# The chunk's gate and up computed once per pair of experts, in matmuls of 416 columns

### Which function is being tuned?

```python
def _moe(x2d, Wg, Wu, Wd, cw):
    g = jnp.einsum('th,ehi->eti', x2d, Wg)
    u = jnp.einsum('th,ehi->eti', x2d, Wu)
    a = jax.nn.silu(g) * u * cw.T[:, :, None]
    return jnp.einsum('eti,eih->th', a, Wd)
...
w, sel = _routing(x, gate_w)          # top 4 of 32
cw_large = jnp.zeros((T, NUM_EXPERTS), x.dtype).at[rows, sel].add(w)
cw_small = jnp.zeros((T, NUM_CHUNK), x.dtype).at[rows, sel // GROUP].add(w)
large = _moe(x, Wg, Wu, Wd, cw_large)
small = _moe(x, cWg, cWu, cWd, cw_small)
return (large + SMALL_SCALE * small).reshape(B, S, H)
```

### What does the change do?

The rows of the two experts of a pair lie side by side in one tile (`xT`, 2 x 208 columns). The chunk's gate and up leave `gate_up` and become `pair_gate_up`, run once in the step of the pair's first expert, with 416 columns and one bank each for gate and up (the second half of `pair`, and `vl`, which the experts did not use). SiLU, product and split of the chunk's part are done once per pair in tiles of 416 columns, after the first expert's own; `down` reads the half of its expert from `aTc`. Cut to its core (counters of the semaphores and the zeroing of pads are left out where they only follow):

```diff
-        xT = [[sb(f"xT_{part}{n}", [P, NC, CAP], F32R) for part in ("hi", "lo")] for n in range(2)]
-        aT = [[sb(f"aT_{part}{n}", [P, 3, 2 * P], F32R) for part in ("hi", "lo")] for n in range(2)]
+        xT = [sb(f"xT_{part}", [P, NC, 2, CAP], F32R) for part in ("hi", "lo")]
+        aT = [[sb(f"aT_{part}{n}", [P, 2, 2 * P], F32R) for part in ("hi", "lo")] for n in range(2)]
+        aTc = [[sb(f"aTc_{part}{n}", [P, 2, 2 * P], F32R) for part in ("hi", "lo")] for n in range(2)]
         xg = [ctx_sb[:, n, 0:2, :] for n in range(2)]
         y_sb = [ctx_sb[:, n, 2:4, :] for n in range(2)]
-        act_g = sp_sb[:, :, :].rearrange("p h k -> p (h k)")[:, 0:3 * CAP].rearrange("p (k n) -> p k n", k=3)
-        act_a = probs_buf[:, H * S:H * S + 3 * CAP].rearrange("p (k n) -> p k n", k=3)
+        act_g = probs_buf[:, 0:4 * CAP].rearrange("p (k n) -> p k n", k=4)
+        act_a = probs_buf[:, H * S:H * S + 4 * CAP].rearrange("p (k n) -> p k n", k=4)
...
+        rows_ps = tpair[:, :, :].rearrange("p a b -> p (a b)").rearrange("p (c n) -> p c n", c=NC)
         g_bank = [xb, pair[:, 0, :], pair[:, 1, :]]
+        pair_bank = [pair[:, 1, 0:2 * CAP], vl[:, 0:2 * CAP]]
         y_bank = [qo, ko]
...
-                w, cw, xs = gu[x.par], cgu[x.pair_par], xT[x.par]
+                w = gu[x.par]
 
                 parts = [[lambda p, c, s=s: w[p][:, c, s * P:(s + 1) * P] for s in range(2)],
-                         [lambda p, c: w[p][:, c, 2 * P:3 * P]],
-                         [lambda p, c, s=s: cw[p][:, s, c, :] for s in range(2)]]
+                         [lambda p, c: w[p][:, c, 2 * P:3 * P]]]
                 for j, group in enumerate(parts):
-                    pe.wait_ge(sg["mul_done"], x.e * 3 + (j + 1 + 3 * CREDIT - 3))
+                    pe.wait_ge(sg["mul_done"], x.e * 2 + (j + 1 + 2 * CREDIT - 2))
                     for s, lhsT in enumerate(group):
                         dst = g_bank[j][:, s * CAP:(s + 1) * CAP]
                         for c in range(NC):
                             for n, (pw, px) in enumerate(PARTS):
-                                last = nc.tensor.matmul(dst, lhsT(pw, c), xs[px][:, c, :],
+                                last = nc.tensor.matmul(dst, lhsT(pw, c), xT[px][:, c, x.par, :],
                                                         start=(c == 0 and n == 0), stop=(c == NC - 1 and n == 2))
                     last.then_inc(sg["gu_done"], 1)
 
+            def pair_gate_up(x):
+
+                pe.wait_ge(sg["xlo_done"], x.e + 2 + CREDIT)
+                pe.wait_ge(sg["pair_mul_done"], x.half + CREDIT)
+                cw = cgu[x.pair_par]
+                for s in range(2):
+                    for c in range(NC):
+                        for n, (pw, px) in enumerate(PARTS):
+                            last = nc.tensor.matmul(pair_bank[s], cw[pw][:, s, c, :],
+                                                    xT[px][:, c, :, :].rearrange("p a n -> p (a n)"),
+                                                    start=(c == 0 and n == 0), stop=(c == NC - 1 and n == 2))
+                last.then_inc(sg["pair_gu_done"], 1)
+
             def down(x):
                 pe.wait_ge(sg["alo_done"], x.e + 1 + CREDIT)
+                pe.wait_ge(sg["pair_alo_done"], x.half + 1 + CREDIT)
...
-                a, w, cw = aT[x.par], dn[x.par], cdn[x.pair_par]
+                a, w, ac, cw = aT[x.par], dn[x.par], aTc[x.pair_par], cdn[x.pair_par]
...
-                terms += [(a[pa][:, 2, tokens], cw[pw][:, :]) for pa, pw in PARTS]
+                terms += [(ac[pa][:, x.par, tokens], cw[pw][:, :]) for pa, pw in PARTS]
...
                 gate_up(x)
+                if x.first_of_pair:
+                    pair_gate_up(x)
                 if x.ahead(-1) is not None:
                     down(x.ahead(-1))
...
+                act.wait_ge(sg["gu_done"], (x.e - 1 + CREDIT) * 2)
+                act.wait_ge(sg["pair_gu_done"], x.half + CREDIT)
+                copy(xT[0][:, :, x.par, :], rows_ps[:, :, 0:CAP]).then_inc(sg["xhi_done"], 1)
...
-                act.wait_ge(sg["gu_done"], (x.e + CREDIT) * 3 + 1)
-                act.wait_ge(sg["mul_done"], (x.e + CREDIT) * 3)
+                act.wait_ge(sg["gu_done"], (x.e + CREDIT) * 2 + 1)
+                act.wait_ge(sg["mul_done"], (x.e + CREDIT) * 2)
                 silu_large(CAP).then_inc(sg["silu_done"], 1)
-                act.wait_ge(sg["gu_done"], (x.e + CREDIT) * 3 + 3)
-                nc.scalar.activation(act_g[:, 2, :], g_bank[2][:, 0:CAP], ACT.Silu).then_inc(sg["silu_done"], 1)
+
+            def pair_silu(x):
+                act.wait_ge(sg["pair_gu_done"], x.half + 1 + CREDIT)
+                act.wait_ge(sg["pair_mul_done"], x.half + CREDIT)
+                nc.scalar.activation(act_g[:, 2:4, :].rearrange("p k n -> p (k n)"), pair_bank[0],
+                                     ACT.Silu).then_inc(sg["pair_silu_done"], 1)
...
-                act.wait_ge(sg["mul_done"], (x.e + CREDIT) * 3 + 3)
-                copy(aT[x.par][0][:, :, 0:CAP], act_a).then_inc(sg["ahi_done"], 1)
+                act.wait_ge(sg["mul_done"], (x.e + CREDIT) * 2 + 2)
+                copy(aT[x.par][0][:, :, 0:CAP], act_a[:, 0:2, :]).then_inc(sg["ahi_done"], 1)
+
+            def pair_a_hi(x):
+                act.wait_ge(sg["pair_mul_done"], x.half + 1 + CREDIT)
+                copy(aTc[x.pair_par][0][:, :, 0:CAP], act_a[:, 2:4, :]).then_inc(sg["pair_ahi_done"], 1)
...
                 silu(x)
                 d_hi(x)
                 a_hi(x)
+                if x.first_of_pair:
+                    pair_silu(x)
+                    pair_a_hi(x)
                 if x.ahead(-1) is not None:
                     y_out(x.ahead(-1))
...
-                lo(xT[x.par], tpair[:, :, 0:2 * CAP], lambda t: t[:, :, :].rearrange(
-                    "p (a c) n -> p a (c n)", a=2)).then_inc(sg["xlo_done"], 1)
+                lo(xT, rows_ps[:, :, 0:CAP], lambda t: t[:, :, x.par, :]).then_inc(sg["xlo_done"], 1)
...
+            def pair_multiply(x):
+                dve.wait_ge(sg["pair_alo_done"], x.half + CREDIT)
+                dve.wait_ge(sg["pair_silu_done"], x.half + 1 + CREDIT)
+                v.scalar_tensor_tensor(out=act_a[:, 2:4, :].rearrange("p k n -> p (k n)"),
+                                       in0=act_g[:, 2:4, :].rearrange("p k n -> p (k n)"), scalar=SMALL_SCALE,
+                                       in1=pair_bank[1], op0=ALU.mult, op1=ALU.mult).then_inc(sg["pair_mul_done"], 1)
...
-                lo(aT[x.par], act_a[:, 0:3:2, :], lambda t: t[:, 0:3:2, 0:CAP]).then_inc(sg["alo_done"], 1)
+                lo(aT[x.par], act_a[:, 0, :], lambda t: t[:, 0, 0:CAP]).then_inc(sg["alo_done"], 1)
+
+            def pair_a_lo(x):
+                dve.wait_ge(sg["pair_ahi_done"], x.half + 1 + CREDIT)
+                lo(aTc[x.pair_par], act_a[:, 2:4, :], lambda t: t[:, :, 0:CAP]).then_inc(sg["pair_alo_done"], 1)
...
                 multiply(x)
                 d_lo(x)
                 a_lo(x)
+                if x.first_of_pair:
+                    pair_multiply(x)
+                    pair_a_lo(x)
                 if x.ahead(-1) is not None:
                     y_out(x.ahead(-1))
```

More of the change, by code:

```diff
@@ L224, in perceiver_moe @@
         cdn = [[sb(f"cdn_{part}{n}", [P, D], F32R) for part in ("hi", "lo")] for n in range(2)]
-        xT = [[sb(f"xT_{part}{n}", [P, NC, CAP], F32R) for part in ("hi", "lo")] for n in range(2)]
-        aT = [[sb(f"aT_{part}{n}", [P, 3, 2 * P], F32R) for part in ("hi", "lo")] for n in range(2)]
+        xT = [sb(f"xT_{part}", [P, NC, 2, CAP], F32R) for part in ("hi", "lo")]
+        aT = [[sb(f"aT_{part}{n}", [P, 2, 2 * P], F32R) for part in ("hi", "lo")] for n in range(2)]
+        aTc = [[sb(f"aTc_{part}{n}", [P, 2, 2 * P], F32R) for part in ("hi", "lo")] for n in range(2)]
         xg = [ctx_sb[:, n, 0:2, :] for n in range(2)]
         y_sb = [ctx_sb[:, n, 2:4, :] for n in range(2)]
-        act_g = sp_sb[:, :, :].rearrange("p h k -> p (h k)")[:, 0:3 * CAP].rearrange("p (k n) -> p k n", k=3)
-        act_a = probs_buf[:, H * S:H * S + 3 * CAP].rearrange("p (k n) -> p k n", k=3)
+        act_g = probs_buf[:, 0:4 * CAP].rearrange("p (k n) -> p k n", k=4)
+        act_a = probs_buf[:, H * S:H * S + 4 * CAP].rearrange("p (k n) -> p k n", k=4)
         idx = [sb(f"idx{n}", [P, 2, 2], I32) for n in range(4)]
         back = [sb(f"back{n}", [P, 2, 2], I32) for n in range(4)]
+        rows_ps = tpair[:, :, :].rearrange("p a b -> p (a b)").rearrange("p (c n) -> p c n", c=NC)
         g_bank = [xb, pair[:, 0, :], pair[:, 1, :]]
+        pair_bank = [pair[:, 1, 0:2 * CAP], vl[:, 0:2 * CAP]]
         y_bank = [qo, ko]
         names_b = ("xT_full xhi_done xlo_done whi_done wlo_done gu_done silu_done mul_done dhi_done dlo_done ahi_done "
-                   "alo_done y0_full y1_full y0_done y1_done").split()
+                   "alo_done y0_full y1_full y0_done y1_done pair_gu_done pair_silu_done pair_mul_done pair_ahi_done "
```

(33 more changed lines are left out.)

### What did one profiled run look like?

How to read it: one execution, slowest core, us unless ns; L and a number is a source line. 1 busy time by engine, 2 the same in 40 slices (tenths; PEclk the granted TensorE clock), 3 DMA queues, 4 the chain that set the end, 5 groups by cost and what they waited for, 6 DMA issues and landing times.

```text
span 669.1 us, 14608 instructions
## 1 busy us (share of the span) xinstructions
PE 582.2 (87%) x5118; PEld 501.3 (75%) x5119; DVE 425.1 (64%) x837; ACT 277.9 (42%) x464; POOL 259.8 (39%) x211
## 2 busy tenths in 40 slices
PE   4899898989889896129999999999999999999860
PEld 3687584857576573129999999999999999999740
DVE  2645848576665736667866766677767877767410
ACT  2431222313131211216665655566665776656310
POOL 5001031220303032242656564656666665665230
PEclk9999999999899898659999999999999999999995
DMA  8603030302111000646998989887998999996644
GB/s 305 225 2 113 1 114 2 112 25 87 43 69 47 0 33 1 204 124 157 246 255 219 246 187 242 202 208 195 274 231 218 236 209 261 248 246 116 162 66 142
DMA packets 95066, 101.56 MB, mean 152 GB/s; under 512 B 27853, under 2 KB 61645, under 8 KB 95008
## 3 DMA queue, kind: packets, MB, share of 16 engines
q1 hardware_dynamic: 81280, 78.36, 39.8%
q0 software_dynamic: 13760, 22.86, 18.2%
HBM read 87.75 MB, written 21.02 MB: 163 GB/s over the span
## 4 chain that ended last, share of the span: by engine, by line
PE 58%; issue 22%; DVE 6%; POOL 5%; DMA 5%; ACT 1%; SPq 1%; POOLq 0%; DVEq 0%; ACTq 0%
PE pair L910 18%; PE bank L934 13%; PE bank L910 12%; POOL list_scratch L569 3%; PE tpair L883 3%; PE tpair L682 3%; PE bank L740 3%; PE bank L709 2%; DMA x_scratch<-ctx_sb,back 2%; PE tpair L884 1%; POOL rstd L519 1%; POOL x_scratch L607 1%; DMA ctx_sb<-xn_scratch,idx 1%; DMA mask_u<-in_mask_BxS_bk_dram 1%; PE bank L732 1%
## 5 line engine op out<-in xcount | busy, mean ns | idle before, releaser
L607 POOL DMA_INDIRECT x_scratch<-ctx_sb,back x64 | 125.9, 1967 | 119.2 <-issue 48.1
L594 POOL DMA_INDIRECT ctx_sb<-xn_scratch,idx x64 | 77.2, 1207 | 32.3 <-issue 25.4
L519 POOL TENSOR_TENSOR rstd<-vare,neghalf 128x1 f32<-128x1 f32 x24 | 13.6, 567 | 189.4 <-DVE vare L1156 189.1
L910 PE MATMUL bank<-xT_hi,gu_hi 128*128 128x208 f32 x256 | 72.5, 283 | 0.0
L910 PE MATMUL bank<-xT_lo,gu_hi 128*128 128x208 f32 x256 | 71.2, 278 | 0.0
L910 PE MATMUL pair<-xT_lo,cgu_hi 128*128 128x208 f32 x256 | 70.7, 276 | 0.0
L910 PE MATMUL bank<-xT_hi,gu_lo 128*128 128x208 f32 x256 | 70.7, 276 | 0.0
L910 PE MATMUL pair<-xT_hi,cgu_lo 128*128 128x208 f32 x256 | 70.1, 274 | 0.0
L910 PE MATMUL pair<-xT_hi,cgu_hi 128*128 128x208 f32 x256 | 69.8, 273 | 0.0
L1401 DVE TENSOR_TENSOR dn_lo<-wvT,dn_hi 128x1024 fp32r<-128x1024 f32 x32 | 39.4, 1232 | 25.8 <-ACT cdn_hi L1096 17.3
L910 PEld LDWEIGHTS bank<-xT_hi,gu_hi 128*128 128x128 f32 x256 | 50.1, 196 | 0.0
(11 more groups left out here) (218 smaller groups left out, 1553.7 us busy)
## 6 DMA issues: line engine op xcount, KB each, us to landing
wvT<-in_L_ffn_Wd_dram SPq DMA_DIRECT2D x33, 256.0 KB, 4.6
wvT<-in_L_ffn_Wd_dram SPq DMA_DIRECT2D x66, 128.0 KB, 5.3
ctx_sb<-in_ctx_dram SPq DMA_DIRECT2D x8, 1024.0 KB, 5.2
wqT<-in_L_ffn_Wg_dram SPq DMA_DIRECT2D x17, 384.0 KB, 4.9
wqT<-in_L_ffn_Wu_dram SPq DMA_DIRECT2D x17, 384.0 KB, 6.8
wkT<-in_L_ffn_Wg_dram SPq DMA_DIRECT2D x16, 384.0 KB, 4.8
wkT<-in_L_ffn_Wu_dram SPq DMA_DIRECT2D x16, 384.0 KB, 5.8
woT<-in_L_ffn_cWg_dram SPq DMA_DIRECT2D x17, 256.0 KB, 5.8
```

The source lines that it names most:

```text
L519: nc.gpsimd.tensor_tensor(rstd[:, col:col + 1], vare[:, col:col + 1], neghalf[:, :], ALU.pow).then_inc(sig[f"{n}_rstd"], 1)
L594: return nc.gpsimd.indirect_dma_start(dst, None, xn_dram, bass.IndirectOffsetOnAxis(ap=at, axis=0), bounds_check=B * S - 1, oob_is_err=False)
L607: return nc.gpsimd.indirect_dma_start(acc_dram, bass.IndirectOffsetOnAxis(ap=at, axis=0), src, None, compute_op=ALU.add)
L910: last = nc.tensor.matmul(dst, lhsT(pw, c), xs[px][:, c, :], start=(c == 0 and n == 0), stop=(c == NC - 1 and n == 2))
```

### How long did it take before?

| | |
|---|---|
| median of 3 runs | 672.76 us |
| profiled execution, its time / its span | 670.99 us / 669.1 us |
| TensorE matmul busy | 582.2 us, 87% of the span |
| VectorE / ScalarE / GpSimd busy | 425.1 / 277.9 / 259.8 us |
| chunk matmuls (pair<-xT,cgu), three rows of 256 | 70.7, 70.1 and 69.8 us busy |
| chain that ended last | TensorE 58%, issue 22%, VectorE 6% |
| VectorE near 420 us: splits of rows, expert's gate and up weights, chunk's, down weights | 1.02, 1.76, 1.22, 1.29 us each |
| VectorE there: the two products of the expert, its own split in two parts, output | 0.38, 0.37, 0.37, 0.59, 0.75 us each |

### What did the forecast say?

The prediction took TensorE to set the time in the expert stage. Chunk matmuls saving 0.73 us per pair, 11.7 us over 16 pairs, with data movement volume unchanged and no long waits, gave likeliest 661.5 us, range 656 to 668 us.

### What happened to the run time?

Faster: a run takes 0.66% less time than it did.

The changed kernel takes 667.71 us (median of 16 runs, 664.75 to 670.18) and the kernel before 672.01 us (median of 16 runs on the same chips, 669.6 to 675.39). The ratio is 0.9934, 95% interval 0.9918 to 0.9949. It is 4.3 us faster, where 11 us were forecast; 667.71 us lies just inside the upper end of the stated range. The profiled execution of the changed kernel took 668.89 us, with a span of 666.5 us.

A forecast was written before the change was run, and what follows sets the result against it.

The forecast's parts named there:

- the price of the matmuls: Expert stage, chunk matmuls: 0.193 us for 416 columns; a pair 4.63 us instead of 5.36 us, 11.7 us less over 16 pairs.
- the longer and shorter steps: Each pair's first step about 2 us longer, second about 2.7 us shorter; VectorE's short-step backlog runs into the next long step.
- a few tenths: TensorE in the expert stage under the new order: no wait expected over a few tenths of a microsecond.
- strongest rival: Each short step: TensorE waits about 1 us for VectorE's splits or a transfer, 16 us in all, ending at 677 us; slower 0.06.
- Whatever TensorE no longer has to do comes off the end: Expert stage: TensorE sets the time, so its 11.7 us saving shortens the kernel if the new order adds no waits.

### Why was the prediction wrong?

**The main cause.** The kernel became only 4.3 us faster because GpSimd's loop of gathers and row adds, which had been hidden behind TensorE, could not follow it. TensorE saved 12.85 us of chunk matmuls and gave most of it back waiting for that loop, running slowly after the waits, and at the end. With the loop relieved (second adds and second halves of gathers, those for an expert's tokens 128 to 207, only for experts of over 128 tokens, the add of expert 29 ahead of the overflow's gather, the new pads zeroed by ScalarE) the changed kernel took 659.3 us, and the kernel before with the same relief, but for the pads that it does not have, 670.6 us. There the same pairing is worth 11.2 us. In the profiled executions of these two kernels the expert stage is 12.4 us shorter with the change (323.3 against 335.7 us), so nearly all that TensorE saved shows in it, where it was 6.1 us without the relief.

**Right: the price of the matmuls.** The prediction put a 416-column matmul at 0.193 us by a straight line between 208 and 512 columns; it measured 0.190 us, and the sum 12.85 us where 11.7 us were forecast. By the Trainium skill ("TensorE: Matmul & The Clock Gate", section "Back-to-back issue gap") an isolated matmul of N columns is spaced N / 2.4 + 2.5 ns, by which joining two would save 2.5 ns (an estimate). The trace does not agree: 2 x 111.7 - 190 = 33 ns, and it decides. The same section says that in a stream with weight loads both operations set the spacing, and gives 131 ns at 512 columns; the matmuls of 512 columns here start 231 ns apart (16 in 3.69 us), so that figure does not fit them either.

**Right in the main: VectorE and ScalarE matter little.** The prediction asked whether the longer and shorter steps leave these two behind, and found time enough. With the new order but the old matmuls of 208 columns the kernel took 674.1 us, 2.0 us over the kernel before. About 1.3 us of it lie at the first transposes (7.42 us against 6.16 us in the profiled executions), and about 0.7 us in the third expert's step, where its gate and up wait for VectorE's product of the second expert. The prediction allowed for "a few tenths". Its strongest rival, a wait of about 1 us in each short step for VectorE's splits or for a transfer, did not come about: transfers did hold TensorE up, but in few places.

**Wrong: "Whatever TensorE no longer has to do comes off the end".** The step that failed was to check the new speed against VectorE and ScalarE alone. That no matmul waited before showed that the other engines kept up with the old speed, not what room they had. GpSimd starts the add of an expert only when the last one has landed. In the kernel before, adds started 7.4 to 12 us apart, and it already waited 40.6 us for landings between 300 and 620 us, with the DMA engines 80 to 98% busy in stretches of 40 us. A short pair of steps, with one block of down each, fell with the change from two times 9.5 us to 18.2 us in all, 9.1 us per expert. In the changed kernel the adds of the six experts ahead of its longest wait for rows started 10.7 us apart in the mean; with the second adds left away (next item) those of the same six came 9.4 us apart. The prediction had no term for this loop: it stood at nothing, without a reason.

- In the middle, gathers behind late adds came late. The profiled execution waited 3.3 us in all, 3.1 us of it at once, and TensorE ran slower after that wait. Two other executions with the loop unrelieved waited 4.5 and 2.6 us. With the second adds left away where the list holds spare rows only (experts of at most 128 tokens), no wait is left there; that kernel took 660.8 us against 667.7 us, while the same edit gave the kernel before 2.1 us, and there at the end and not in the stage.
- The transfers compete. With the gate and up loads of the loop cut to a quarter the pairing was worth 9.8 us (670.9 to 661.1 us), at unchanged work for TensorE, VectorE and ScalarE. By the Trainium skill ("DMA: Bandwidth & Descriptors", section "Issuing engines are not separate DMA queues") transfers issued from GpSimd and SyncE run on the same 16 DMA engines and interleave; these runs agree: with SyncE's weight loads cut, GpSimd's wait for its own adds to land (300 to 620 us) fell from 56.3 to 11.4 us in the changed kernel and from 40.6 to 10.7 us in the kernel before.
- At the end, the last output waited for the add of expert 29 to land, 12.7 us after the start of the last downs (9.8 us before). Moving that add ahead of the overflow's gather brought it to 7.0 us, but the overflow pass then ended last: from the last downs to the end of the span the trace has 39.8 us instead of 42.7 us. The median moved by 0.9 us, which its scatter hides. In the kernel before the add landed just as the last down ended: a gain in the last steps had nowhere to go. Even with everything relieved the end is 3.0 us longer in the changed kernel (39.8 against 36.8 us): TensorE stands idle for 3.1 us until the rows of the overflow pass land, and the pass's 40 gate and up matmuls then take 7.1 us against 4.7 us, at a mean granted clock of 0.65 against 1.00.
- At the start, four new zeroings of pads moved VectorE's first weight split by about 1 us, onto GpSimd's issue of a gather, which took 2.47 us instead of 1.39 us. With the zeroings on ScalarE it took 1.40 us. One execution of the kernel before, with only the add of expert 29 moved, had such an issue (2.43 us) without any new zeroing, so the split can fall there by chance too. In time this part is about 1.2 us in the traces, and not to be seen in the medians.

**Not settled.** How the 8.5 us between 12.85 us and 4.3 us divide in an average execution: the waits in the middle differ from one execution to the next, and stage and end are read from one profiled execution of each kernel. For the 1.6 us between 12.85 us and 11.2 us these show two places, about 0.7 us in the third expert's step and the longer end; no kernel removed either. How much of the end goes to the lower clock and how much to the late rows of the overflow pass was not tested apart.

### What carries over to other kernels?

An engine that never waits is the limit at today's speed only. Before pricing a gain on it, measure the loop time of every other engine with its transfers, one that waits for its own transfers above all, and let the step get no shorter than the longest of these loops. Where the gain then shows less than its sum, relieve the suspected loop in both kernels, old and new: the difference of the two pairs tells what the change is worth and what held it back.

### What did the runs show of the hardware?

A late gather cost TensorE its clock as well. The granted clock by windows in the profiled execution of the changed kernel (columns: window, length, busy us and instructions of TensorE, its weight loads, VectorE, ScalarE and GpSimd, granted clock, DMA share, GB/s):

```profile
...
570.00:573.00 3.00, 3.00 (x16) 2.48 (x14) 1.33 (x3) 0.97 (x2) 1.62 (x2) 1.00 1.08 329
573.00:576.00 3.00, 0.19 (x1) 0.00 (x0) 1.25 (x2) 0.77 (x2) 2.39 (x3) 1.00 1.09 272
576.00:579.00 3.00, 2.71 (x15) 2.71 (x16) 0.12 (x1) 1.01 (x2) 1.45 (x2) 0.62 1.06 227
579.00:582.00 3.00, 3.00 (x24) 3.00 (x24) 1.71 (x2) 2.44 (x3) 1.16 (x1) 0.81 0.08 24
```

TensorE was idle for 3.1 us; the clock then fell from 2.4 GHz to 1.2 GHz for part of the next two windows (0.62 and 0.81), the transposes of that step took 1.3 us instead of 0.9 us and its gate and up 5.3 us instead of 4.1 us: a wait of 3.1 us cost about 4.7 us. The overflow pass at the end shows the same. In all seven executions with the new order TensorE had been idle for 2.1 to 3.3 us ahead of its transposes, and its 40 gate and up matmuls took 6.2 to 7.3 us at a mean granted clock of 0.63 to 0.75. In the five executions of the kernel before and its variants the transposes followed the last down at once; in three of them the 40 matmuls took 4.7 us at 1.00, and in two 6.4 us at 0.73.

GpSimd's issue of a gather takes 0.96 us at the shortest. What lengthens it is not a subtraction of two SBUF operands on VectorE at the same time, but one that is already running when the issue starts. Of 754 such issues in the twelve traces 246 started inside a subtraction that makes a low part of weights (`gu_lo`, 1.76 us, and the like); 229 of these ended 0.8 to 1.0 us after the subtraction, however early they had started, up to 2.53 us in all. The 141 that started first, with the subtraction behind them, took 0.96 to 1.10 us; the other 17 started within 0.05 us of the subtraction's start and took 1.0 us. By the Trainium skill ("GPSIMD Engine Reference", section "Specifications") GpSimd's SBUF interfaces are shared with VectorE and contended by its instructions with two SBUF inputs. The traces agree for an issue that comes second, and not for one that comes first.
